# Rotating the keys beside a short attention: sines one pair ahead, cosines before the low parts

## The edit

`cm` gets a second buffer, 6 KB in each of 125 partitions. On GpSimd the sines of pair m+1 are issued before its sum of pair m, and wait for the sums of pair m-1. On VectorE the cosines of pair m stand before the low parts of pair m-1, where they stood behind the first two of them.

```diff
@@ -181,7 +181,8 @@
         self.G = G
         self.cosN, self.sinN = keep.sb("cosN", [KP, NC * D]), keep.sb("sinN", [KP, NC * D])
         self.cn = keep.sb("cn", [KP, 2, 2, NC * D])
-        self.cm = G["xn"][0:KP].rearrange("p t h -> p (t h)")[:, 0:2 * NC * D].rearrange("p (b n) -> p b n", b=2)
+        early = G["xn"][0:KP].rearrange("p t h -> p (t h)")[:, 0:2 * NC * D].rearrange("p (b n) -> p b n", b=2)
+        self.cm = [early, keep.sb("cm", [KP, 2, NC * D])]
         self.out_n, self.out_t = G["kvn_out"], G["kvt_out"]
 
     def start(self, st):
@@ -222,9 +223,9 @@
     def sines(self, pool, m):
         if m >= 2:
             pool.wait_ge(self.in_n[m % 2], m // 2 * 32)
-        if m:
-            pool.wait_ge(self.sum_n, 2 * m)
-        pool.tensor_tensor(self.cm[:], self.cn[:, m % 2],
+        if m >= 2:
+            pool.wait_ge(self.sum_n, 2 * m - 2)
+        pool.tensor_tensor(self.cm[m % 2][:, :, :], self.cn[:, m % 2],
                            self.sinN[:, :].unsqueeze(1).broadcast_to([KP, 2, NC * D]),
                            ALU.mult).then_inc(self.sin_n, 1)
 
@@ -239,7 +240,7 @@
         if m:
             eng.wait_ge(self.turned, 3 * m)
             eng.wait_ge(self.out_n, 32 * m)
-        cn, cm = (v.rearrange("p b (c e d) -> p c b e d", e=2, d=D // 2) for v in (self.cn[:, m % 2], self.cm[:]))
+        cn, cm = (v.rearrange("p b (c e d) -> p c b e d", e=2, d=D // 2) for v in (self.cn[:, m % 2], self.cm[m % 2]))
         cr = self.cr[:].rearrange("p c b (e d) -> p c b e d", e=2)
         eng.tensor_tensor(cr[:, :, :, e], cn[:, :, :, e], cm[:, :, :, 1 - e], ALU.add).then_inc(self.sum_n, 1)
 
@@ -924,10 +925,10 @@
                     for g in range(2):
                         dve.wait_ge(maxed, 2 * m + g + 1)
                         dve.tensor_tensor(scored(m, g), scored(m, g), of_rows(mx, g), ALU.subtract).then_inc(centred, 1)
+                    rot.cosines(dve, m)
                     if m:
                         rot.turned_lows(dve, m - 1, 0)
                         rot.turned_lows(dve, m - 1, 1)
-                    rot.cosines(dve, m)
                     if m == LAST:
                         rot.turned_lows(dve, m - 1, 2)
                         rot.sums(dve, m, 0)
@@ -988,8 +989,10 @@
             def _(pool):
                 pool.memset(p[:, :, :, S:], 0.0).then_inc(padded, 1)
                 pool.wait_ge(G["ahead_in"], G["ahead_expected"])
+                rot.sines(pool, 0)
                 for m in range(B // 2):
-                    rot.sines(pool, m)
+                    if m < LAST:
+                        rot.sines(pool, m + 1)
                     rot.sums(pool, m, 1)
 
 

```

## The program it belongs to

```python
def _rotate_half(x):
    h = x.shape[-1] // 2
    return jnp.concatenate([-x[..., h:], x[..., :h]], axis=-1)
...
kv_rope = kv_c * cos[None] + _rotate_half(kv_c) * sin[None]   # kv_c: (16, 1500, 64)
...
x = x + jnp.tanh(g_xattn[0]) * _L0_xattn_ref(_layernorm(x, axis=-1), ctx_512, ...)
x = x + jnp.tanh(g_ffn[0]) * _L0_ffn_ref(...)
x = x + jnp.tanh(g_xattn[1]) * _L1_xattn_ref(_layernorm(x, axis=-1), ctx_512, ...)
...
```

## Where the time went without the edit

| | before |
|---|---|
| median of 3 runs, us | 2367.67 (2362.88 to 2371.65) |
| profiled execution: time, span, us | 2373.84, 2371.2 |
| granted TensorE clock, mean | 0.951 |
| busy in the whole span, us: PE, DVE, ACT, POOL | 2231.8, 1477.4, 950.0, 1093.5 |
| of one pair, 129 to 140 us, busy us: PE, DVE, ACT, POOL | 7.24, 9.63, 5.66, 5.24 |
| of the same 11 us: granted clock, share of DMA, GB/s | 0.81, 0.86, 266 |

### Profiler output for the unedited kernel

The page is one execution under the profiler, slowest core; times in us unless marked ns, Lnnn a source line. Parts: engine busy times, 40 slices in busy tenths (PEclk is TensorE's granted clock), DMA queues, the critical chain, the costliest instruction groups (busy, mean ns, idle before and its releaser), DMA issues. The chain is left out here.

```text
span 2371.2 us, 38624 instructions
## 1 busy us (share of the span) xinstructions
PE 2231.8 (94%) x13822; PEld 1570.7 (66%) x13822; DVE 1477.4 (62%) x2468; ACT 950.0 (40%) x1433; POOL 1093.5 (46%) x612
## 2 busy tenths in 40 slices
PE   6768999999999999899999999899899999998998
PEld 4447998765555557666555555798555555567997
DVE  2765445277777756787777775511777777745444
ACT  1442443235445552212545545111345445534443
POOL 0330332027777770363777777011067777732332
PEclk9878999799999998899999999879899999998999
DMA  4482732275455523125454542187655544403332
GB/s 82 132 258 77 228 115 66 62 186 131 101 132 117 119 47 128 43 78 128 111 122 110 136 99 68 58 292 276 197 125 116 124 112 108 106 9 106 118 115 81
DMA packets 123974, 285.60 MB, mean 120 GB/s; under 512 B 33371, under 2 KB 76207, under 8 KB 119900
## 3 DMA queue, kind: packets, MB, share of 16 engines
q1 hardware_dynamic: 123164, 281.96, 44.5%
q0 software_dynamic: 672, 1.84, 0.2%
HBM read 237.15 MB, written 46.41 MB: 120 GB/s over the span
## 5 line engine op out<-in xcount | busy, mean ns | idle before, releaser
L1254 DVE TENSOR_REDUCE keep_top<-banks 128x1 f32<-128x500 f32 x945 | 604.5, 675 | 241.0 <-PE banks L1164 235.1
L1324 ACT ACTIVATE att_ex<-banks 125x896 f32<-125x896 f32 x576 | 524.3, 919 | 235.7 <-PE banks L1157 215.9
L1189 PE MATMUL banks<-att_ex,att_v 125*64 125x448 f32 x2304 | 464.7, 545 | 0.0
L1377 POOL TENSOR_TENSOR att_acc<-att_acc,att_ex 125x896 f32<-125x896 f32 x186 | 391.7, 2106 | 74.0 <-ACT att_ex L1324 60.8
L1164 PE MATMUL banks<-keep_kh,keep_qt 64*128 64x500 f32 x1230 | 369.7, 422 | 2.2 <-DVE keep_top L1254 1.2
L1377 POOL TENSOR_TENSOR att_acc<-att_acc,att_two 125x896 f32<-125x896 f32 x141 | 297.3, 2108 | 161.2 <-DVE att_two L1266 161.2
L1189 PEld LDWEIGHTS banks<-att_ex,att_v 125*64 125x64 f32 x2304 | 152.5, 136 | 247.1 <-issue 187.7
L1157 PE MATMUL banks<-att_sh,att_on 64*125 64x448 f32 x1152 | 296.2, 364 | 0.0
L1157 PE MATMUL banks<-att_ql,keep_kh 64*125 64x448 f32 x1152 | 295.2, 362 | 0.0
L1692 PE MATMUL banks<-moe_xs,moe_w 128*128 128x448 f32 x1272 | 279.6, 370 | 4.2 <-DVE moe_w L1788 2.6
L1266 DVE TENSOR_TENSOR att_two<-att_ex 125x896 f32<-125x896 f32 x144 | 243.0, 1687 | 59.6 <-ACT att_ex L1324 57.2
(11 more groups left out here) (275 smaller groups left out, 2796.4 us busy)
## 6 DMA issues: line engine op xcount, KB each, us to landing
keep_kh<-kvt_hi SPq DMA_DIRECT2D x96, 375.0 KB, 5.2
att_kl<-kvt_lo SPq DMA_DIRECT2D x96, 375.0 KB, 7.3
q_rows<-mats_q SPq DMA_DIRECT2D x24, 896.0 KB, 4.4
keep_qt<-q_rows SPq DMA_DIRECT2D x96, 224.0 KB, 5.9
moe_raw<-L_experts_dram SPq DMA_DIRECT2D x53, 384.0 KB, 4.1
att_v<-kvn SPq DMA_DIRECT2D x24, 720.0 KB
sort_wu<-L_experts_dram SPq DMA_DIRECT2D x14, 1024.0 KB, 8.0
moe_cb<-comb_rows SPq DMA_DIRECT2D x62, 224.0 KB
```

Source lines behind the costliest of these rows:

```text
L1189: last = pe.matmul(PS[WEIGHED][64 * e:64 * e + 64, 0:HALF], v[:, s // 2, u, s % 2, :], ex[:, u % RING, e, :], start=u == 0, stop=u == UNIT ...
L1254: dve.tensor_reduce(top[:, s % 2, n // NS, n % NS:n % NS + 1], PS[6 + (PIECES * s + n) % 2][:, 0:SB], AX.X, ALU.max).then_inc(mx_done, 1)
L1324: act.activation(ex[:, u % RING], scored, ACT.Exp).then_inc(exp_done, 1)
L1377: pool.tensor_tensor(a, a if n else ex[:, 0], two[:, i] if k == 2 else ex[:, k], ALU.add).then_inc(gathered, 1)
```

## Timing with the edit

New time over old: 1.0175, so slower.

The kernel after takes 2410.38 us, the median of four runs (2409.76 to 2410.99); the kernel before took 2366.65 us beside it (2362.88 to 2371.65). The ratio is 1.0175, with a 95% interval of 1.0159 to 1.0191: 43.7 us slower, 0.4 us above the upper end of the forecast range.

The account below looks back on a forecast made before the run. The prediction took a circle of load, sines and sum to bound the short attention: 5 x 6.6 = 33 us more, with about a microsecond added at the start and given back at the end. It forecast 2401 us, between 2391 and 2410.

Parts of the forecast that it names:

- one circle of load, sines and sum: Short attention: the sum of pair m waits for the load of m+1, the load of m+2 for that sum.
- The turn: Short attention, each pair: 13.2 us of load, 3.4 of sines and 1.8 of sum, 18.4 us instead of 11.8.
- The old period: Short attention before the change: 11.8 us a pair, from value stores at 105.86 and, two pairs later, 129.39 us.
- The start: Start of the short attention: about a microsecond more; pairs 0 and 1 loaded ahead, pair 2's load alone on the queue.
- the five circles: Short attention: five circles carry the loads of pairs 3 to 7, 5 x 6.6 = 33 us more.
- The end: End of the short attention: about a microsecond less, the last pair's softmax being done while GpSimd waits.
- VectorE's gap of 19.7 us: VectorE ahead of the low parts: 19.7 us idle, put down to ScalarE's high parts; cosines ahead would fill it.
- the case of loads that land well ahead: Short attention: sums would not wait, VectorE's 19.7 us would partly close, about 2355 us; faster by over 0.5%: 0.03.

## Afterwards

### Why the prediction was right, and where its sizes were off

The forecast was 2401 us, between 2391 and 2410; 2410.38 was measured. The forecast added 33 us, all in the stage of the short attention, and in the traces that stage grew by 39.1.

**The main cause holds.** The prediction said that GpSimd's sum of a pair, put behind the sines of the next pair, would wait for that pair's load, and that the next load would wait for that sum: one circle of load, sines and sum for each pair, where the load had two periods to land in. The trace after shows it: 13.1 us from value store to landing, 3.4 of sines, 1.8 of sum, 18.3 us a turn, and GpSimd's waits for loads grow from 19.1 to 76.4 us. With GpSimd's order alone put back the kernel took 2371.9 us, a ratio of 1.0015 to before; with VectorE's order alone put back it stayed at 2407.82 us; and with the load issued ahead of the stores, and nothing else of the change touched, it fell from 2410.38 to 2373.27 us. So the change is slower because it puts the latency of a load, once each pair, between two sums.

**The turn was sized well, the period that it replaced was not.** Forecast was a turn of 18.4 us; the five measured, from the value store of pair 1 to that of pair 6, are 92.1 / 5 = 18.4. The old period was put at 11.8 us, half of one stretch of two pairs, while the five periods of the kernel before took 56.9 us, 11.4 each. Five turns therefore cost 92.1 - 56.9 = 35.2 us and not 33.

**The start was undersized.** It was put at about a microsecond more, with the load of pair 2 alone on the queue and outside the five circles. From the first sines to the value store of pair 1 it is 94.97 - 73.36 = 21.6 us before and 99.33 - 73.05 = 26.3 after, 4.7 us more. Half of that, 2.4 us, comes ahead of the value store of pair 0 (82.43 - 73.36 = 9.1 before, 84.51 - 73.05 = 11.5 after) and is VectorE held up by GpSimd: the first cosines, 1.75 us before, took 4.13 beside the second pair's sines, which now stand right behind the first. The other half, 2.3 us, comes between the value stores of pairs 0 and 1 (12.5 before, 14.8 after), and it is a sixth circle: the load of pair 2 landed 8.9 us after pair 0's value store began (84.51 to 93.41), its sines took 3.4, and the sum of pair 1 behind them 2.5. The end gave back 0.8 us, from the stores of pair 6 to the last low part (21.1 before, 20.3 after), about as forecast. 4.7 + 35.2 - 0.8 is the 39.1 us by which the stage grew.

**The rest of the 43.7 us is not located.** The medians differ by 43.7 us, the two profiled spans by 36.5. The program outside the stage took 2271.6 us in the trace before, 2269.0 after, and 2265.0 to 2268.3 in the three experiments, so one trace of each cannot place the 4.6 us between 39.1 and 43.7. The profiled execution of the kernel before took 2373.84 us, 7.2 above that kernel's median, and the one after 0.6 below its own; beside the 2368.7 us that the kernel before took in its later 19 runs the difference would be 41.7.

**The way to a gain was not shown.** The prediction said that cosines ahead would fill VectorE's gap of 19.7 us ahead of the low parts, and priced the case of loads that land well ahead at about 2355 us. With VectorE's new order and GpSimd's old one the wait ahead of the low parts did fall, from 19.7 to 9.0 us, but cosines waited 13.1 us for their sines instead, and the kernel was no faster (2371.9 against 2368.7 us). With the load issued ahead of the stores, and the change otherwise whole, it took 2373.27. In neither run did the loads land well ahead: GpSimd's sines still waited 18.4 us for them in the first and 39.8 us in the second. So the price of 2355 us stays untested.

### What to carry to other kernels

Moving work one step ahead on an in-order engine moves its waits ahead too: before doing it, ask what the work waits for, and whether anything that now stands behind it helps to bring that about. Here a load with two periods to land was turned into one that must land within each, and the cost per step could be added up from the trace of the kernel before: landing plus sines plus sum, less the old period. Where a transfer sits in such a circle, look at its place in the issuing queue: the same load landed 13 us after the sums behind three stores, and 6 us after them ahead of the stores.

### What the runs showed of the hardware

In the kernel after, VectorE's cosines and GpSimd's sums and sines did not run side by side. At 115.60 us cosines started 0.07 us behind a sum of GpSimd that ended at 117.32, and took 3.33 us in place of 1.75: they ended 1.61 us after GpSimd did, as if they had only then begun. In the first pair cosines started during GpSimd's sines, which ended at 79.87, and ended at 81.48, again 1.61 us later. The other way round, GpSimd's sum at 96.80 us took 2.50 us in place of 1.79 while VectorE worked on its own half until 97.66.

The Trainium skill's page "SBUF — State Buffer", section "Who interferes with whom", says that a VectorE instruction with two inputs in SBUF and a GpSimd instruction that reads SBUF exclude each other for a whole instruction. The trace agrees, with 3.33 us against 1.75. In the five periods it cost nothing that shows: with VectorE's order put back the cosines were 7.8 us shorter in total (24.2 to 16.4) and the five periods no shorter (92.1 to 93.4). At the start it cost 2.4 us. With the load issued ahead of the stores GpSimd's sums took 2.50 to 2.52 us in the five turns in place of 1.79, as VectorE's half of each sum was still running when they started.

How late a load lands depended on what was issued ahead of it on the same queue: 13.1 us from the sums behind a value store and two turned stores, 5.9 us ahead of them. SyncE's issue of the load also took 0.75 us in place of 3.27 for its two parts. The Trainium skill's page "DMA: Bandwidth & Descriptors", section "Two DMAs through the same engine are not ordered", says that within one queue of one DMA engine descriptors start in order; the 13.1 and 5.9 us agree with that.
